# Experts on sorted tokens, in 40 tiles gathered and scattered through DRAM, instead of every expert on every token

### What does this kernel compute?

```python
def _L0_ffn_ref(x, Wr, Wg, Wu, Wd):
    ...
    logits = jnp.einsum('bsh,he->bse', x, Wr)
    probs = jax.nn.softmax(logits, axis=-1)
    topk_w, topk_idx = jax.lax.top_k(probs, TOP_K)
    topk_w = topk_w / jnp.sum(topk_w, axis=-1, keepdims=True)
    ...
    cw = jnp.zeros((T, E), dtype=x.dtype).at[jnp.arange(T)[:, None], idxf].add(wf)
    gate = jax.nn.silu(jnp.einsum('th,ehi->tei', xf, Wg))
    hidden = gate * jnp.einsum('th,ehi->tei', xf, Wu)
    out = jnp.einsum('tei,eih,te->th', hidden, Wd, cw)
    return out.reshape(B, S, H)
x = x + _L0_attn_ref(_layernorm(x, axis=-1), ...)
x = x + _L0_ffn_ref(_layernorm(x, axis=-1), L0_ffn_Wr, L0_ffn_Wg, L0_ffn_Wu, L0_ffn_Wd)
```

### What does the change do?

The routing now works on all tokens at once. VectorE picks each token's two experts with comparisons; TensorE counts how many tokens stand before each one in its expert's list, with a triangular matrix of ones; each expert's list is rounded up to whole tiles of 128 slots, which makes at most 40 tiles. 32 one-hot products invert the assignment into `source` (which token a slot reads) and `dest` (which row of `y_rows` it writes). The normed tokens are stored to DRAM, in `xn_rows`. For each tile, GpSimd's queue gathers 128 rows; TensorE transposes them, computes gate and up with the tokens stationary and the weights moving (352 columns), transposes the hidden rows and computes the down product; the expert's number is loaded from memory into a register, which addresses the weights. ScalarE copies the output, and GpSimd's queue scatters it to `y_rows`. When all is scattered, the two outputs of each token are loaded back and combined on VectorE. The loops over tiles are written out, not hardware loops.

```diff
-NJ = E * NI
-NY = 3
-DLAG = 3
-CWT = 2 * NI + 1
+NTL = S * TOPK // P + E - 1
+KT = TOPK * T
+NG4 = 4
+NY4 = 4
+AHEAD = 3
+ROWS = TOPK * S
...
+        xn_rows = nc.dram_tensor("xn_rows", (S, D), F32).ap()
+        y_rows = nc.dram_tensor("y_rows", (ROWS, D), F32).ap()
+        xn_d = xn_rows.rearrange("(t p) d -> p t d", p=P)
+        y_d = y_rows.rearrange("(k t p) d -> p k t d", p=P, k=TOPK)
...
             for s in range(NS):
                 t4 = slice(s * SUP, (s + 1) * SUP)
+                sp.wait_ge(r_n4, s + 1)
+                sp.dma_start(xn_d[:, t4, :], xn[:, t4, :]).then_inc(xn_stored, 16)
+            for n in range(NY4):
+                sp.wait_ge(scattered[n], 16 * (NTL // NY4))
+            for s in range(NS):
+                t4 = slice(s * SUP, (s + 1) * SUP)
+                for k in range(TOPK):
+                    sp.dma_start(yk[k][:, t4, :], y_d[:, k, t4, :]).then_inc(yk_loaded[s], 16)
+            for s in range(NS):
+                t4 = slice(s * SUP, (s + 1) * SUP)
...
+            def gather(j):
+                if j >= NG4:
+                    pool.wait_ge(xt_full, j - NG4 + 1)
+                pool.indirect_dma_start(xg[j % NG4][:], None, xn_rows,
+                                        bass.IndirectOffsetOnAxis(ap=source[:, j:j + 1], axis=0),
+                                        bounds_check=S - 1, oob_is_err=False).then_inc(gathered[j % NG4], 16)
+            def scatter(j):
+                pool.wait_ge(y_ready, j + 1)
+                pool.indirect_dma_start(y_rows, bass.IndirectOffsetOnAxis(ap=dest[:, j:j + 1], axis=0),
+                                        ye[j % NY4][:], None,
+                                        bounds_check=ROWS - 1, oob_is_err=False).then_inc(scattered[j % NY4], 16)
+            pool.wait_ge(xn_stored, 16 * NS)
+            pool.wait_ge(lists_ready, 1)
+            for j in range(NTL + AHEAD):
+                if j < NTL:
+                    gather(j)
+                if j >= AHEAD:
+                    scatter(j - AHEAD)
 
         @block.scalar
...
+                act.activation(xT[s % 2][:], tp, ACT.Copy).then_inc(r_T, 1)
...
+            for it in range(NTL + 3):
+                if it < NTL:
+                    j = it
+                    if j >= 2:
+                        act.wait_ge(u_full, j - 1)
+                    act.wait_ge(xt_full, j + 1)
+                    act.activation(xh[j % 2][:], tp[:, 0:P], ACT.Copy).then_inc(xh_ready, 1)
+                if 1 <= it < NTL + 1:
+                    j = it - 1
+                    if j >= 2:
+                        act.wait_ge(h_ready, j - 1)
+                    act.wait_ge(g_full, j + 1)
+                    act.activation(gate[j % 2][:], g_bank[j % 2], ACT.Silu).then_inc(silu_done, 1)
+                if 2 <= it < NTL + 2:
+                    j = it - 2
+                    if j >= 2:
+                        act.wait_ge(y_full, j - 1)
+                    act.wait_ge(ht_full, j + 1)
+                    act.activation(h_hi[j % 2][:].rearrange("p c n -> p (c n)"), ht_bank[j % 2], ACT.Copy).then_inc(hh_ready, 1)
+                if 3 <= it:
+                    j = it - 3
+                    if j >= NY4:
+                        act.wait_ge(scattered[j % NY4], 16 * (j // NY4))
+                    act.wait_ge(y_full, j + 1)
+                    act.activation(ye[j % NY4][:], y_bank, ACT.Copy).then_inc(y_ready, 1)
...
+            step = Chain(topk, 0)
+            all_e = [P, T, E]
+            iota_t = iota[:].unsqueeze(1).to_broadcast(all_e)
+            v.wait_ge(tables, 9)
+            v.wait_ge(r_logit, NS)
+            step(v.tensor_scalar(logit[:], ps[:, 0, 0:T * E].rearrange("p (t e) -> p t e", t=T), 1.0, None, ALU.mult))
+            for k, src in ((0, logit), (1, logit2)):
+                step(v.tensor_reduce(out=top2[:, k, :], in_=src[:], axis=AX, op=ALU.max))
+                step(v.tensor_tensor(same[:], src[:], top2[:, k, :].unsqueeze(2).to_broadcast(all_e), ALU.is_equal))
+                step(v.scalar_tensor_tensor(cand[:], same[:], -16.0, iota_t, ALU.mult, ALU.add))
+                step(v.tensor_reduce(out=first[:], in_=cand[:], axis=AX, op=ALU.min))
+                step(v.tensor_scalar(first[:], first[:], 16.0, None, ALU.add))
+                step(v.tensor_tensor(pick[:, k, :, :], iota_t, first[:].unsqueeze(2).to_broadcast(all_e), ALU.is_equal))
+                if k == 0:
+                    step(v.scalar_tensor_tensor(logit2[:], pick[:, 0, :, :], NEG, logit[:], ALU.mult, ALU.add))
+            v.tensor_tensor(gap[:], top2[:, 1, :], top2[:, 0, :], ALU.subtract).then_inc(gap_ready, 1)
+            step(v.tensor_tensor(taken[:].rearrange("p e t -> p t e"), pick[:, 0, :, :], pick[:, 1, :, :], ALU.add))
+            step(v.tensor_tensor_scan(upto[:].rearrange("p e t -> p (e t)"), within[:].rearrange("p e t -> p (e t)"),
+                                      taken[:].rearrange("p e t -> p (e t)"), 0.0, ALU.mult, ALU.add))
+            v.tensor_tensor(earlier[:], upto[:], taken[:], ALU.subtract).then_inc(taken_ready, 1)
...
+            v.wait_ge(ranked, 1)
+            step(v.tensor_tensor(over[:], ps[:, 3, 0:E].unsqueeze(2).to_broadcast([P, E, T]),
+                                 hundreds[:].unsqueeze(1).to_broadcast([P, E, T]), ALU.is_gt))
+            step(v.tensor_reduce(out=ntile[:], in_=over[:], axis=AX, op=ALU.add))
...
+            step(v.tensor_tensor(place[:], ps[:, 2, 0:E * T].rearrange("p (e t) -> p e t", e=E),
+                                 tbase[:].unsqueeze(2).to_broadcast([P, E, T]), ALU.add))
+            for k in range(TOPK):
+                last = v.tensor_tensor(chosen[:, k, :, :], pick[:, k, :, :], place[:].rearrange("p e t -> p t e"), ALU.mult)
+            step(last)
+            step(v.tensor_reduce(out=slot[:], in_=chosen[:].rearrange("p k t e -> p (k t) e"), axis=AX, op=ALU.add))
+            step(v.tensor_copy(slot_i[:], slot[:]))
+            v.tensor_scalar(row_i[:], slot_i[:], 7, None, ALU.arith_shift_right)
+            step(v.tensor_scalar(col_i[:], slot_i[:], P - 1, None, ALU.bitwise_and))
+            v.tensor_copy(row_f[:], row_i[:])
+            step(v.tensor_copy(col_f[:], col_i[:]))
+            step(v.tensor_tensor(in_tile[:], row_f[:].unsqueeze(2).to_broadcast([P, KT, NTL]),
+                                 tilenum[:].unsqueeze(1).to_broadcast([P, KT, NTL]), ALU.is_equal))
+            v.tensor_tensor(codes[:, :, 0, :], in_tile[:], rowcode[:].unsqueeze(2).to_broadcast([P, KT, NTL]), ALU.mult)
+            v.tensor_scalar(codes[:, :, 1, :], in_tile[:], tokcode[:, 0:1], None, ALU.mult)
+            for n in range(KT):
+                v.tensor_scalar(in_lane[:, n, :], lane[:], col_f[:, n:n + 1], None, ALU.is_equal).then_inc(laned, 1)
+            step(v.tensor_tensor(passed_end[:], tend[:, 0:E - 1].unsqueeze(1).to_broadcast([P, NTL, E - 1]),
+                                 tilenum[:].unsqueeze(2).to_broadcast([P, NTL, E - 1]), ALU.is_le))
+            step(v.tensor_reduce(out=eid_f[:], in_=passed_end[:], axis=AX, op=ALU.add))
+            v.tensor_copy(eid[:], eid_f[:]).then_inc(eid_ready, 1)
...
+            v.wait_ge(inverted, 1)
+            step(v.tensor_scalar(inverse[:], ps[:, 4, 0:2 * NTL].rearrange("p (k n) -> p k n", k=2), 1.0, None, ALU.mult))
+            step(v.scalar_tensor_tensor(dest_f[:], inverse[:, 0, :], -float(P), inverse[:, 1, :], ALU.mult, ALU.subtract))
+            step(v.tensor_scalar(dest[:], dest_f[:], float(KT * P + P - 1), None, ALU.add))
+            v.tensor_scalar(source[:], dest[:], S - 1, None, ALU.bitwise_and).then_inc(lists_ready, 1)
+            v.wait_ge(egap_ready, 1)
+            step(v.tensor_scalar(wtop[:, 0, :], egap[:], 1.0, None, ALU.add))
+            step(v.reciprocal(wtop[:, 0, :], wtop[:, 0, :]))
+            step(v.tensor_tensor(wtop[:, 1, :], wtop[:, 0, :], egap[:], ALU.mult))
+            for it in range(NTL + 2):
+                if it < NTL:
+                    j = it
+                    if j >= 2:
+                        v.wait_ge(u_full, j - 1)
+                    v.wait_ge(xh_ready, j + 1)
+                    v.tensor_tensor(xl[j % 2][:], tp[:, 0:P], xh[j % 2][:].bitcast(F32), ALU.subtract).then_inc(xl_ready, 1)
+                if 1 <= it < NTL + 1:
+                    j = it - 1
+                    if j >= 2:
+                        v.wait_ge(ht_full, j - 1)
+                    v.wait_ge(silu_done, j + 1)
+                    v.wait_ge(u_full, j + 1)
+                    v.tensor_tensor(hexp[j % 2][:], gate[j % 2][:], u_bank[j % 2], ALU.mult).then_inc(h_ready, 1)
+                if 2 <= it:
+                    j = it - 2
+                    if j >= 2:
+                        v.wait_ge(y_full, j - 1)
+                    v.wait_ge(hh_ready, j + 1)
+                    v.tensor_tensor(h_lo[j % 2][:].rearrange("p c n -> p (c n)"), ht_bank[j % 2],
```

(220 more changed lines are left out.)

154 lines of the change are left out of this document (25 added, 129 removed).

### What does the profiler show before the change?

The page is one execution under the profiler, slowest core; times in us unless marked ns, Lnnn a source line. Parts: engine busy times, 40 slices in busy tenths (PEclk is TensorE's granted clock), DMA queues, the critical chain, the costliest instruction groups (busy, mean ns, idle before and its releaser), DMA issues.

```text
span 931.5 us, 15983 instructions
## 1 busy us (share of the span) xinstructions
PE 853.5 (92%) x4432; PEld 514.4 (55%) x4432; DVE 655.7 (70%) x1268; ACT 544.5 (58%) x1071; POOL 206.7 (22%) x291
## 2 busy tenths in 40 slices
PE   2658999999999999999999999888699999999997
PEld 1335555455555455454555554356577677676675
DVE  2999887387785577683778872146877777777776
ACT  2302766766576767576667668633355555655653
POOL 7362020102111001201010101176702212112112
PEclk9769999999999999999999999979599999999999
DMA  4000000000000000000000000032000000000001
GB/s 98 1 0 1 1 1 2 1 1 2 3 2 1 1 1 1 4 1 1 2 1 1 1 1 1 1 117 70 23 1 1 0 0 0 0 0 0 0 0 45
DMA packets 15048, 9.06 MB, mean 10 GB/s; under 512 B 4128, under 2 KB 14848, under 8 KB 14976
## 3 DMA queue, kind: packets, MB, share of 16 engines
q1 hardware_dynamic: 12768, 7.39, 2.9%
q10 hardware_dynamic: 2208, 0.80, 0.4%
HBM read 7.14 MB, written 1.05 MB: 9 GB/s over the span
## 4 chain that ended last, share of the span: by engine, by line
PE 77%; DVE 10%; issue 6%; ACT 4%; POOL 1%; DMA 1%; DVEq 1%; SPq 0%; ACTq 0%; POOLq 0%
PE ps L1022 15%; PE ps L970 14%; PE ps L1009 9%; PE ps L1135 8%; PE ps L1012 6%; PE ps L1104 5%; PE ps L1106 5%; PE ps L1105 5%; DVE mpart L762 3%; PE ps L996 3%; PE ps L1013 2%; PE ps L1062 2%; ACT probs L610 2%; PE ps L1125 2%; ACT kz L599 1%
## 5 line engine op out<-in xcount | busy, mean ns | idle before, releaser
L762 DVE TENSOR_REDUCE mpart<-ps 128x1 f32<-128x512 f32 (+3 forms) x640 | 355.1, 605 | 84.5 <-PE ps L1009 43.1
L610 ACT ACTIVATE probs<-ps 128x512 f32<-128x512 f32 (+3 forms) x640 | 302.3, 542 | 146.0 <-PE ps L1022 144.4
L1022 PE MATMUL ps<-qmT,kz 128*128 128x512 f32 (+3 forms) x640 | 245.2, 408 | 15.0 <-ACT probs L610 7.8
L1022 PEld LDWEIGHTS ps<-qmT,kz 128*128 128x128 f32 x640 | 118.3, 191 | 86.0 <-ACT probs L610 69.4
L1009 PE MATMUL ps<-kz,qT 128*128 128x512 f32 x384 | 161.8, 426 | 2.2 <-DVE mpart L762 0.7
L970 PE MATMUL ps<-probs,vg 128*32 128x512 f32 (+3 forms) x1280 | 149.9, 541 | 1.3 <-ACT probs L610 1.1
L471 POOL TENSOR_SCALAR_AFFINE_SELECT probs<-probs 128x512 f32<-128x512 f32 x64 | 40.6, 635 | 351.0 <-ACT probs L610 351.0
L1009 PEld LDWEIGHTS ps<-kz,qT 128*128 128x128 f32 x384 | 72.1, 188 | 70.1 <-DVE mpart L762 60.2
L900 DVE TENSOR_TENSOR h_lo<-hexp,h_hi 128x512 fp32r<-128x512 f32 (+1 forms) x108 | 89.1, 828 | 26.5 <-ACT h_hi L639 26.5
L651 ACT ACTIVATE gate<-ps 128x512 f32<-128x512 f32 (+1 forms) x108 | 63.8, 594 | 61.1 <-PE ps L1106 61.1
L917 DVE TENSOR_TENSOR hexp<-gate,ps 128x512 f32<-128x512 f32 (+1 forms) x108 | 74.2, 687 | 34.9 <-PE ps L1106 20.2
(11 more groups left out here) (141 smaller groups left out, 885.3 us busy)
## 6 DMA issues: line engine op xcount, KB each, us to landing
wgu<-in_L_ffn_Wg SPq DMA_DIRECT2D x9, 176.0 KB, 2.3
wgu<-in_L_ffn_Wu SPq DMA_DIRECT2D x9, 176.0 KB, 2.5
wdn<-in_L_ffn_Wd SPq DMA_DIRECT2D x9, 128.0 KB, 2.5
x_in<-in_L_attn_x SPq DMA_DIRECT2D x4, 256.0 KB, 4.4
out<-attn SPq DMA_DIRECT2D x4, 256.0 KB, 2.5
w_sb<-in_L_attn_W ACTq DMA_DIRECT2D x2, 256.0 KB, 4.9
wdn<-in_L_ffn_Wd SPq DMA_DIRECT2D x9, 48.0 KB, 2.6
wqkv_sb<-in_L_attn_Wqkv ACTq DMA_DIRECT2D x1, 192.0 KB, 3.4
```

The lines of the kernel that those rows point to most:

```text
L610: act.activation(probs[k % NPS][:, h, off:W], sT[BANK[k * G + h]][:, 0:W - off], ACT.Exp, scale=SCALE).then_inc(exp_done, 1)
L762: v.tensor_reduce(out=mpart[s % 2][:, i, h, c:c + 1], in_=smax[BANK[MAXIMA.index(args)]][:, 0:width], axis=AX, op=ALU.max).then_inc(mx_fre ...
L1022: pe.matmul(sT[BANK[k]][:, 0:W - off], kz[:, h, b * P:(b + 1) * P], qmT[QM[s]][:, off:W], start=True, stop=True).then_inc(st_full, 1)
```

### What were the times without the change?

| | before |
|---|---|
| time, median of 3 runs | 935.38 us (934.43 to 935.39) |
| span of the profiled execution | 931.5 us |
| PE, matmuls | 853.5 us busy, 92%, 4,432 instructions |
| DVE (VectorE) | 655.7 us, 70% |
| ACT (ScalarE) | 544.5 us, 58% |
| POOL (GpSimd) | 206.7 us, 22% |
| DMA | 9.06 MB, 15,048 packets |

### What was predicted before the run?

The expert stage, bound by TensorE before, becomes a serial loop through GpSimd's queue: 690 us ahead, 16 for other turns, 333 for 37 turns, 20 behind, sum 1,059; predicted 1,060 us, range 985 to 1,160.

### Did it help?

Run time went up by 18.4%.

| | before | after |
|---|---|---|
| time, median | 934.9 us (934.42 to 935.39, 4 runs) | 1,106.13 us (1,104.58 to 1,107.27, 4 runs) |
| span of the profiled execution | 931.5 us | 1,103.6 us |
| PE, matmuls | 853.5 us, 92% | 788.5 us, 71% |
| DVE / ACT / POOL | 655.7 / 544.5 / 206.7 us | 537.6 / 456.9 / 235.5 us |
| DMA | 9.06 MB, 15,048 packets | 17.07 MB, 23,953 packets |

The ratio of after to before is 1.184, 95% interval 1.181 to 1.187: slower. All three compute engines with expert work are less busy; only GpSimd, with 80 indirect transfers, is busier.

What follows compares the result with a forecast made beforehand.

Steps and rivals of the forecast that it cites:

- The serial loop: Loop over tiles: from tile 4 no gather is ahead; TensorE, copy, scatter issue, gather issue and landing follow one another, 9 us.
- The waits in a turn outside TensorE: In each turn of the tile loop: copy 0.5 us, two GpSimd issues of 1.2 us each, landing 2.3 us.
- TensorE's part of a turn: TensorE's products and transposes per tile: 2.6 us, 5 us at the half rate; 3.8 us taken, with register loads and waits.
- The number of turns: Tile loop: 37 serial turns of 9 us, 333 us in all, and 16 us for the other turns.
- Ahead of the loop: Routing before the tile loop: some 45 small dependent operations and the wide ones take 25 us; loop begins near 690 us.
- Behind the loop: After the tile loop: the last scatter, the loading back and the combining take about 20 us.
- The other side: Tile loop: issues 0.5 us each, landing 1.7 us, clock high; turn 5 us, end near 910 us; faster given 7%.
- What the change was to save: Expert stage, 259 us bound by TensorE before: all but the two experts in nine that a token needs is removed.

### Why was the prediction right, and where a term was off?

The main cause of the slower kernel is the order on GpSimd's queue. Gather j+1 is issued only after the wait for the output of tile j-3, which TensorE makes in the very turn before the one that needs tile j+1; so each tile pays for TensorE's turn, the copy, the scatter's issue, the gather's issue and its landing one after the other, 10.4 us. With the gathers issued two tiles earlier, and nothing else changed, a tile takes 3.1 us and the kernel 838.4 us instead of 1,106.1: below the 934.9 us of the kernel before. The indirect transfers by themselves are the smaller part: with plain transfers from SyncE's queue in the same serial order (and no sorting) a tile takes 7.8 us and the kernel 1,008.6 us, still slower than before. The forecast was 1,060 us, range 985 to 1,160 us, slower with 92%.

- *The serial loop* was read from the diff and is as forecast. TensorE was idle about 197 us until gathers landed.
- *The waits in a turn outside TensorE* were put at 5.2 us (copy 0.5, two issues of 1.2, landing 2.3) and measured 5.1: copy 0.4, the way to the scatter 0.8, its issue 1.0, a gap of 0.3, and the gather with its issue inside 2.6. The sum held; the parts did not: a handover of 0.8 us had no term, and the gather's issue overlaps its landing.
- *TensorE's part of a turn* is the term that was mis-sized: 3.8 us were taken, between 2.6 at the high rate and 5 at the low one, and it measured 5.1. The prediction took the lower clock to be likely for a part of the work; the trace has it for nearly all of it. In a turn the granted clock read 0.50 (1.2 GHz) for the first 4.65 us of TensorE's work, 1.00 for the last 0.5 us and the 2.9 us of idle time behind it, and 0.50 again from there on. Six products took 2.12 us, against 1.06 us at 1.00 with the gathers two tiles earlier. The idle time has a part in this: 18 extra products in the gap of each tile, with the order left as it was, brought 12 of 35 turns down to about 8.4 us, with TensorE's part at the higher clock, and the kernel to 1,081.4 us, where 1,030 was expected. Why the other turns did not follow stays open. The 1.3 us, times 36 turns, are 47 us, as much as the whole miss from 1,060 to 1,106; the other differences cancel.
- *The number of turns* was 36, not 37, and the turns without a wait (first three and last) took 22 us, not 16. These two nearly cancel: 9 us less and 6 us more. The last five of the 36 took 10.9 to 11.6 us instead of 10.2.
- *Ahead of the loop* the forecast was a start near 690 us, and it begins at 690.0. The biggest piece of the routing is 32 one-hot rows on VectorE, 5.3 us; most of the dependent operations on 144 elements took 0.3 to 0.4 us, where 0.2 to 0.25 was taken. The 3.8 us from the finished lists to the first tile (686.2 to 690.0) had no term of their own. So that the sum came out to the microsecond is partly luck.
- *Behind the loop* 20 us were forecast and 19.5 us are there: 2.9 us until the last scatter has landed, 7.2 us until the second of four blocks is back, and 9.4 us for combining what is left and storing it.
- *The other side* was a turn of 5 us with an end near 910 us, from issues of 0.5 us each, a landing of 1.7 us and a clock that stays high. It was added up too low: in the same serial order these terms, with the 2.6 us for TensorE at the high rate and the copy of 0.5 us, give 5.8 us, and the forecast's own sum then ends near 941 us, no faster than before. The measured terms were far from it: 1.0 us an issue, 2.56 us from issue to landing, and the clock down. With the gathers issued one tile earlier a turn did take 5.04 us and the kernel 911.4 us, but by another way: two turns shared one wait.
- What the change was to save is real: it shows once the gathers are issued two tiles earlier. The expert work then takes 126.5 us (691.58 to 818.06) instead of 259.4. The routing, the stores and loads give back about 38 us of that (24 ahead, 15 behind).

The prediction cited the Trainium skill's page "DMA: Bandwidth & Descriptors" (Latency and other measured facts): first byte about 1 us on the GpSimd path and 0.6 us on the others. The traces go the same way: from issue to landing a gather of 64 KB took 2.56 us from GpSimd's queue and 1.89 us as a plain transfer from SyncE's. The plain transfer read rows that lie together, so the path may not be all of the 0.67 us between them. The larger difference lies ahead of both: 2.12 us from the copy's end to the gather's issue, against 0.4 us.

### What carries over to other kernels?

- In a queue that works in order, a wait for an output delays every load behind it. Count the turns between the wait and the use of the load: if the lag of the consumer's pipeline equals the lead of the loads, there is no lead at all, whatever the number of buffers. Here four buffers stood ready, and issuing the gathers two tiles earlier was worth 268 us of 1,106.
- A load that is late can cost twice when it idles TensorE: once for the wait and once for the clock of the work behind it. Here, between the kernel as changed and the one with gathers two tiles earlier, these were 5.1 us and about 2 us of each turn.
- Price the chain through all engines per tile, not the busy shares: all three busy engines got less work here and the kernel became 18% slower.

### What did the runs show of the hardware?

- With TensorE at work 5 us and idle 5 us in turn, the granted clock came late: it read 0.50 for the first 4.65 us of the work, 1.00 for the last 0.5 us of it and for 2.9 us of idle time, and 0.50 again before the next tile. So most of the higher clock was given when there was nothing to do. The Trainium skill's page "TensorE: Matmul & The Clock Gate" (Part 1: The HAM clock gate) says that the half rate is the resting state and activity lifts it. These turns agree, and so does the run with 18 extra products in each gap, where 12 of 35 turns took 8.3 to 8.6 us in place of 9.5 or more, with 1.00 in the windows of the one shown. With gathers issued two tiles earlier the clock was at 1.00 in most windows, but one stretch does not fit: from 741.4 to 751.2 us it read 0.50, with TensorE busy without a break. There the measurement stands.
- Shorter idle times kept the products at the lower clock too: with plain transfers in the serial order TensorE waited at most 2.9 us for the gather in a turn of 7.8 us, and in the turn shown its six products still took 2.12 us, at 0.50.
- An indirect transfer of 128 rows of 512 bytes held GpSimd for 1.02 us, and another 0.31 us passed before the next; a pair per tile is 2.7 us, close below the 3.1 us that a turn takes with gathers two tiles earlier.
- Reading the expert's number into a register on TensorE's queue (a load of 0.30 us and a register operation of 0.15 us) stands between the transpose and the first product. In the kernel as changed TensorE's array was idle there for 0.37 us in the turn shown; with gathers two tiles earlier it was idle there in about half of the turns, 9.1 us in 19 times.
- In the last turns before the end of the gathers a gather took 3.5 to 3.8 us in place of 2.56, and the last five turns with a wait took 10.9 to 11.6 us. The cause stays open; no run was made for it.
